# Listing the rows with edges by one-hot products on TensorE instead of a scatter to DRAM, in a graph convolution on 8 cores

## The diff under test

- The 56 scatters, the list in DRAM and both readings of it are gone. Per window of 1,024 rows (8 tiles, 4 batches) PE makes the running ranks of the marked rows, DVE splits a rank into slot and group and makes two one-hot tensors, and PE multiplies them into `ps_idx`; DVE adds that to `row_sum` and copies the closed groups into `row_at`, from which the gathers read.
- Groups 0 to 7 can be gathered once the fifth window is listed, while the stream still runs; the others after the next windows. The ring holds three groups for all; the gathers go in one order from 0 to 12, without branches. A list that needs more than 13 groups takes a branch (`extra_groups`) in the middle.
- x lies in front of each row of `adj`, so that a part is 2,080 numbers and the transposed slice 1,024.
- In the stream DVE adds 6 of the 8 column tiles, PE counts the other two; ACT writes its unused output to SBUF and zeroes no ring; GpSimd zeroes all of it.
- The work on the own rows' `base` comes after DVE's sums of group 0; PE multiplies one own block behind each of the first eight groups.

```diff
+WT = 8
+W = TILES // WT
+WB = WT // B
+BOUND = (1, 3, 4, 6, 8, 9)
+GROUPS = 13
+ALL_GROUPS = TILES
+FIRST_GATHER = 4
+DVE_TILES = 6
+VC = DVE_TILES * P
 H = 4
-HALF = N // H
-GRING = 2
-EARLY = 1 + GRING
-EARLY_BATCHES = 8
-EARLY_TAKEN = BATCHES - 4
+ROW = N + F
+PART = ROW // H
+
+START = (F,) + (0,) * (H - 1)
+V_COLS = (900,) + (960,) * (H - 1)
+GRING = 3
 TRING = 4
-TABLE = OWN + F
-ENTRY = 16
-V_COLS = 960
-PARTS = 2 * H + 1
-SKIP = 16384
+EXTRA_AT = 6
...
-            def load(b):
+            for b in range(BATCHES):
                 if b >= CRING:
 
                     sp.wait_ge(found, (b - CRING + 1) * B)
                     sp.wait_ge(own_added, b - CRING + 1)
+                    sp.wait_ge(c_counted, b - CRING + 1)
                 sp.dma_start(c_ring[:, b % CRING],
-                             table[b * B * P:(b + 1) * B * P, 0:OWN].rearrange("(k p) i -> p k i", p=P))\
+                             own_t[b * B * P:(b + 1) * B * P].rearrange("(k p) i -> p k i", p=P))\
                   .then_inc(c_in[b % CRING], 16)
...
+                if b == CRING:
+                    sp.dma_start(w_t[:], w_t_in).then_inc(const_in, 16)
+                    sp.dma_start(bias[:], b_in.to_broadcast([P, F])).then_inc(const_in, 16)
+                    sp.dma_start(base[:], x_own.rearrange("(r p) f -> p r f", p=P)).then_inc(base_in, 16)
+            for b in range(OWN_BATCHES):
...
-            sp.wait_ge(early_float, 1)
-            sp.wait_ge(scattered, TILES * 16)
-            sp.dma_start(list_buf, list_rows).then_inc(list_in, 16)
...
+            def gather(g):
+                pool.wait_ge(at_ready, max(window_of(g), FIRST_GATHER) + 1)
+                if g >= TRING:
+                    pool.wait_ge(multiplied, g - TRING + 1)
...
                 for h in range(H):
...
+                    if g >= GRING:
+
+                        pool.wait_ge(v_summed, (g - GRING) * H + h + 1)
+                        pool.wait_ge(a_summed, (g - GRING) * H + h + 1)
+                        if h == 0:
+                            pool.wait_ge(x_turned, g - GRING + 1)
                     nc.gpsimd.indirect_dma_start(
-                        out=a_part(g, h), out_offset=None, in_=rest,
-                        in_offset=bass.IndirectOffsetOnAxis(ap=rest_at[:, h, g:g + 1], axis=0),
...
+                        out=a_part(g, h), out_offset=None, in_=rest[h],
+                        in_offset=bass.IndirectOffsetOnAxis(ap=row_at[:, g:g + 1], axis=0),
+                        bounds_check=last_row, oob_is_err=False).then_inc(a_in[a_place(g, h)], 16)
+
...
+            pool.wait_ge(ring_zeroed, GRING * H)
+            for g in range(GROUPS):
+                gather(g)
+                if g == GRING - 1:
+                    pool.wait_ge(own_deg_ready, 1)
+                    nc.gpsimd.tensor_tensor(own_dinv[:], own_deg[:], neg_half[:], ALU.pow).then_inc(own_dinv_ready, 1)
+                if g >= GRING:
+                    root(g - GRING)
+                if g == EXTRA_AT + GRING:
+                    extra_groups(pool, extra_group)
+            for g in range(GROUPS - GRING, GROUPS):
+                root(g)
...
-
                     act.wait_ge(found, k - 1)
-                nc.scalar.activation(unused(k), c_ring[:, (k // B) % CRING, k % B], ACT.Abs,
-                                     accum_out=col_abs[:, k:k + 1]).then_inc(found, 1)
-                if k % B == B - 1 and 1 <= k // B <= (1 + GRING) * H // 2:
-                    if k // B == 1:
-                        act.wait_ge(const_set, 8)
-                    nc.scalar.copy(a_ring[:, k // B - 1], zero[:].to_broadcast([P, HALF])).then_inc(ring_zeroed, 1)
+                nc.scalar.activation(junk[:, k % 2], c_tile(k), ACT.Abs, accum_out=col_abs[:, k:k + 1])\
+                  .then_inc(found, 1)
...
+            def number(w):
+                dve.wait_ge(ranked, w + 1)
+                dve.wait_ge(first_ready, w)
+                nc.vector.tensor_scalar(rank[:], ps_rank[:, 0:WT], first_rank[:, w:w + 1], None, ALU.add)\
+                  .then_inc(rank_ready, 1)
+                nc.vector.tensor_scalar(first_rank[:, w + 1:w + 2], ps_rank[:, WT:WT + 1], first_rank[:, w:w + 1],
+                                        float(closed(w) * P if w + 1 < W else 0), ALU.add, ALU.max)\
+                  .then_inc(first_ready, 1)
+                dve.wait_ge(rank_ready, w + 1)
+                nc.vector.tensor_scalar(rank_slot[:], rank[:], P - 1, None, ALU.bitwise_and).then_inc(split_ready, 1)
+                nc.vector.tensor_scalar(rank_group[:], rank[:], 7, None, ALU.arith_shift_right).then_inc(split_ready, 1)
+                if w >= 1:
+
+                    dve.wait_ge(indexed, w)
+                dve.wait_ge(split_ready, 2 * w + 2)
+                nc.vector.tensor_tensor(group_hot[:], group_no[:].unsqueeze(1).to_broadcast([P, WT, ALL_GROUPS]),
+                                        rank_group[:].unsqueeze(2).to_broadcast([P, WT, ALL_GROUPS]), ALU.is_equal)\
+                  .then_inc(group_hot_made, 1)
+                nc.vector.tensor_tensor(slot_hot[:], slot_rank[:].unsqueeze(1).to_broadcast([P, WT, P]),
+                                        rank_slot[:].unsqueeze(2).to_broadcast([P, WT, P]), ALU.is_equal)\
+                  .then_inc(hot_ready, 1)
+                dve.wait_ge(group_hot_made, w + 1)
+                dve.wait_ge(number_ready, w + 1)
+                nc.vector.tensor_tensor(group_hot[:], group_hot[:],
+                                        marked_no[:, w * WT:(w + 1) * WT].unsqueeze(2).to_broadcast([P, WT, ALL_GROUPS]),
+                                        ALU.mult).then_inc(hot_ready, 1)
+
+            def list_rows(w):
+                dve.wait_ge(indexed, w + 1)
+                new = slice(closed(w - 1) if w else 0, closed(w))
+                nc.vector.tensor_tensor(row_sum[:], row_sum[:], ps_idx, ALU.add).then_inc(sum_ready, 1)
+                dve.wait_ge(sum_ready, w + 1)
+                nc.vector.tensor_copy(row_at[:, new], row_sum[:, new]).then_inc(at_ready, 1)
...
+                w, step = b // WB - 1, b % WB
+                if w >= 0:
+                    if step == 0:
+                        mark(w)
+                    if step == 1:
+                        number(w)
+                    if step == 2:
+                        list_rows(w)
...
+            nc.vector.tensor_scalar(own_deg[:], ps_own_deg, 1.0, None, ALU.add).then_inc(own_deg_ready, 1)
+
+            def own_base():
+                dve.wait_ge(own_deg_ready, 1)
...
+            for g in range(GROUPS):
+                sum_part(g, 0)
+                sum_part(g, 1)
+                sum_part(g, 2)
+                if g == 0:
+                    sum_part(g, 3)
+                    own_base()
+                    add_bias(g)
+                else:
+                    add_bias(g)
+                    sum_part(g, 3)
+                scale(g)
+                if g == EXTRA_AT:
+                    extra_groups(dve, extra_group)
...
+            def rank_rows(w):
+
+                pe.wait_ge(mark_ready, w + 1)
+                if w >= 1:
+
+                    pe.wait_ge(rank_ready, w)
+                    pe.wait_ge(first_ready, w)
+                first = w * WT
+                nc.tensor.matmul(ps_rank, ones[:], zeros[:, 0:WT + 1], start=True, stop=False)
+                nc.tensor.matmul(ps_rank[:, 0:WT], before[:], marks[:, first:first + WT], start=False, stop=False)
+                for t in range(1, WT + 1):
+                    done = nc.tensor.matmul(ps_rank[:, t:WT + 1], ones[:], marks[:, first:first + WT + 1 - t],
+                                            start=False, stop=t == WT)
+                done.then_inc(ranked, 1)
+
+            def index_rows(w):
+                pe.wait_ge(hot_ready, 2 * w + 2)
+                if w >= 1:
+
+                    pe.wait_ge(sum_ready, w)
+                for t in range(WT):
+                    done = nc.tensor.matmul(ps_idx, slot_hot[:, t], group_hot[:, t], start=t == 0, stop=t == WT - 1)
+                done.then_inc(indexed, 1)
+
+            def count_columns(tile, tiles, last=False):
+                for r in tiles:
+                    done = nc.tensor.matmul(ps_own_deg[:, r:r + 1], tile[:, r * P:(r + 1) * P], one[:],
+                                            start=False, stop=last and r == tiles[-1])
+                return done
...
+            for g in range(GROUPS - 1):
+                pe.wait_ge(s_ready, g + 1)
+                pe.wait_ge(*t_landed(g))
+                multiply(t_rows(g), support[:, g % 2], range(OT)).then_inc(multiplied, 1)
+                if g < OT:
+                    multiply(own_block[:, g], own_support[:, g], range(OT))
+                if g == EXTRA_AT:
+                    extra_groups(pe, extra_group)
+                make_support(g + 1)
...
-                multiply(t_row(0), last_support[:], (2 * q, 2 * q + 1))
```

(122 more changed lines are left out.)

458 lines of the change are left out of this document (178 added, 280 removed).

## What the kernel has to compute

```python
x = normal (8192, 128)
adj = (bernoulli(0.000244141) or eye) * uniform(0.05, 1)      # (8192, 8192), f32, nearly all zeros
a_hat = adj + eye
dinv = sum(a_hat, axis=1) ** (-0.5)
a_norm = dinv[:, None] * a_hat * dinv[None, :]
support = x @ W.T + b                                         # (8192, 128)
out = layernorm(x + a_norm @ support)                         # no weight, eps 1e-5
```

## Where the time went without the edit

| what | value |
|---|---|
| time, median of 3 (range) | 361.34 us (360.35 to 361.61) |
| the profiled execution, slowest core | span 358.1 us (cores 341.5 to 358.1) |
| busy in the span: PE, DVE, ACT, POOL | 97.6, 175.4, 156.0, 187.0 us |
| moved by DMA | 96.15 MB, mean 268 GB/s |
| of it by the software queue (scatters, gathers) | 11,184 packets, 60.22 MB |
| the chain that ended last | DMA 59%, issue 15%, DVE 8%, PE 6%, ACT 6% |

### Profiler output for the unedited kernel

One profiled execution on the slowest core, in us unless ns is written; L12 is line 12 of the kernel. 1 busy time (PEld: TensorE's weight loads), 2 busy tenths in 40 slices (PEclk: granted clock), 3 DMA queues, 4 the chain that ended last, 5 costly groups with the idle time before them and its releaser, 6 DMA issues.

```text
span 358.1 us, 2865 instructions; the slowest of 8 cores (341.5 to 358.1 us)
## 1 busy us (share of the span) xinstructions
PE 97.6 (27%) x493; PEld 82.4 (23%) x493; DVE 175.4 (49%) x312; ACT 156.0 (44%) x255; POOL 187.0 (52%) x161
## 2 busy tenths in 40 slices
PE   0010110010110630015974325124043152351640
PEld 0000000000000630004964314224043042241420
DVE  0998879879789400127324343334343433434360
ACT  0899857657550100022424644254354442543620
POOL 9759896069888877781605534433434445200030
PEclk9999999999999999999995555565665555555685
DMA  6999999999999000599999999999999999996201
GB/s 156 322 279 306 319 297 323 326 320 321 311 312 292 10 2 2 151 303 327 323 335 332 337 332 337 338 319 342 327 336 339 329 334 338 309 331 259 105 14 46
DMA packets 22471, 96.15 MB, mean 268 GB/s; under 512 B 3773, under 2 KB 6077, under 8 KB 15933
## 3 DMA queue, kind: packets, MB, share of 16 engines
q0 software_dynamic: 11184, 60.22, 50.9%
q1 hardware_dynamic: 11260, 35.65, 31.9%
HBM read 96.89 MB, written 1.44 MB: 275 GB/s over the span
## 4 chain that ended last, share of the span: by engine, by line
DMA 59%; issue 15%; DVE 8%; PE 6%; ACT 6%; POOL 3%; SPq 1%; POOLq 1%; DVEq 0%; ACTq 0%
DMA a_ring<-rest,rest_at 37%; DMA c_ring<-table 16%; DMA own_block<-own_cols 6%; PE ps_out L699 5%; ACT ps_out L418 4%; DVE own_sum L474 3%; DVE parts L572 2%; POOL a_ring L353 2%; ACT a_ring L423 2%; PE ps_out L719 1%; SPq L270 1%; POOL own_dinv L382 0%; DVE base L567 0%; DVE own_sum L534 0%; DVE stats L610 0%
## 5 line engine op out<-in xcount | busy, mean ns | idle before, releaser
L333 POOL DMA_INDIRECT row_list<-own_support,rank_at x56 | 94.5, 1688 | 26.6 <-issue 13.5
L572 DVE TENSOR_REDUCE parts<-a_ring 128x1 f32<-128x960 f32 x52 | 59.4, 1151 | 73.0 <-DMA a_ring<-rest,rest_at 61.3
L353 POOL DMA_INDIRECT a_ring<-rest,rest_at x44 | 43.8, 995 | 85.1 <-ACT a_ring L432 71.4
L432 ACT ACTIVATE a_ring<-a_ring 128x1088 f32<-128x1088 f32 x52 | 57.6, 1108 | 32.0 <-DMA a_ring<-rest,rest_at 31.6
L699 PE MATMUL ps_out<-support,t_ring 128*128 128x128 f32 x192 | 43.0, 415 | 91.2 <-DVE support L593 91.2
L418 ACT ACTIVATE ps_out<-c_ring 128x1024 f32<-128x1024 f32 x55 | 55.9, 1016 | 24.5 <-DMA c_ring<-table 23.4
L474 DVE TENSOR_TENSOR own_sum<-own_sum,c_ring 128x2048 f32<-128x2048 f32 x27 | 61.9, 2293 | 9.3 <-DMA c_ring<-table 9.0
L699 PEld LDWEIGHTS ps_out<-support,t_ring 128*128 128x128 f32 x192 | 40.2, 318 | 93.7 <-issue 93.7
L432 ACT ACT_TABLE_LOAD x13 | 16.7, 1283 | 47.1 <-DMA a_ring<-rest,rest_at 35.1
L657 PE MATMUL ps_rank<-marks,before 128*128 128x2 bf16 x28 | 4.6, 163 | 92.7 <-DVE marks L478 92.7
L439 ACT COPY x_t<-ps_turn 128x128 f32<-128x128 f32 x13 | 3.5, 265 | 58.2 <-issue 33.0
(11 more groups left out here) (87 smaller groups left out, 155.7 us busy)
## 6 DMA issues: line engine op xcount, KB each, us to landing
c_ring<-table SPq DMA_DIRECT2D x28, 1024.0 KB
own_block<-own_cols SPq DMA_DIRECT2D x4, 1024.0 KB, 20.0
row_list<-own_support,rank_at POOLq DMA_INDIRECT x56
a_ring<-rest,rest_at POOLq DMA_INDIRECT x44, 26.7
base<-x_own SPq DMA_DIRECT2D x1, 512.0 KB, 21.3
out<-base SPq DMA_DIRECT2D x4, 128.0 KB, 1.9
row_list<-t_ring SPq DMA_DIRECT2D x1, 448.0 KB
t_ring<-row_list SPq DMA_DIRECT2D x1, 448.0 KB
```

Source lines behind the costliest of these rows:

```text
L333: nc.gpsimd.indirect_dma_start(out=row_list, out_offset=bass.IndirectOffsetOnAxis(ap=rank_at[:, k:k + 1], axis=0), in_=row_entry[:, k], in ...
L353: nc.gpsimd.indirect_dma_start(out=a_part(g, h), out_offset=None, in_=rest, in_offset=bass.IndirectOffsetOnAxis(ap=rest_at[:, h, g:g + 1], ...
L432: nc.scalar.activation(share, share, ACT.Copy, accum_out=parts[:, g, H + h:H + h + 1]).then_inc(done, 1)
L572: nc.vector.tensor_reduce(parts[:, g, h:h + 1], a_part(g, h)[:, 0:V_COLS], AX_X, ALU.add).then_inc(done, 1)
```

## On the chip

Faster: a run takes 8.0% less time than it did.

The kernel after takes 333.92 us (median of four runs, 331.65 to 336.9) against 361.48 us before; the ratio is 0.920 (95% interval 0.917 to 0.9235), which is 28.8 us of 361.5. The ratio compares undisturbed executions only (of the four after, those of 333.09 and 331.65 us; in the others the cores of one die ran slower or the whole took over 1.5% longer), so it is a little lower than the quotient of the two medians.

The account below looks back on a forecast made before the run. The prediction took both stages as bound by transfers, with 30 us lost idle between them. It summed 361 - 30 (hole gone) + 9 (new hole) - 1 (small packets) = 339 us, between 331 and 349.

Parts of the forecast that it names:

- The transfers bound both stages: Stream and gathers: DMA engines busy 0.98 of the late stream and 1.00 of the gathers, so transfers set the time.
- the hole that 56 scatters of 1.69 us make: Between stream and first adjacency gather: GpSimd's scatters leave transfers idle from about 116.5 to 146.5 us; 30 us go.
- A new hole of about 9 us: Between the stages: ring of three groups full, DVE sums its first part after the own rows' degrees; 9 us return.
- the case that the stream ends last: Between the stages: 14 us of idle transfers then, against 3 or 4 if it ends well before the ring is full.
- One or two us come back from the scatters' small packets: Transfers: without the scatters' small packets one or two us are saved; the sum takes 1 off.
- The new work in the stream costs nothing: Stream: the prediction gives the list and counting work there no term, so no added time.
- DVE and ACT have room in the second stage: Second stage: DVE busy 33 and ACT 35 of 80 us, so PE's new order and the earlier products cost nothing.
- The rival, a core with over 1,664 rows and so an extra group: Ring, middle: an extra group waits some 40 us, giving about 370 us; chance of a slower kernel 0.03.

## Afterwards

### Why the time fell, and which steps of the prediction held

The main cause is that the 56 scatters, and the early reading of their list, left GpSimd's program ahead of the gathers. Before, the transfers were idle for 29.3 us between the end of the stream and the first gather, because GpSimd still issued scatters until 143.2 us; after, the gap was 3.2 us on the same core and 7.6 us at most. It is shown by putting the delay back: with 74 scatters ahead of the gathers in the new kernel (to tensors that nobody reads), the first gather was issued at 151.8 us and the kernel took 358.4 us, a ratio of 0.999 to the old kernel. With 56 of them it took 334.9 (ratio 0.932); the 18 in between are 23 us of GpSimd and cost 23.9 us. With 74, the idle time between the stages, 32.9 us, was 3.6 us longer than in the old kernel and the first gather 7.3 us later, at the same total, so the list from TensorE, the layout, the ring and the loop without branches together account for 1 to 2% at most, gains and losses among them set off.

Step by step:

- *The transfers bound both stages, and the hole that 56 scatters of 1.69 us make costs 30 us, which goes.* For the hole it held: 29.3 us of idle transfers on core 7 became 3.2. The account of it was incomplete, as 14.2 us of GpSimd's lateness were its wait for the first reading of the list. And the transfers did not bound the second stage of the new kernel: its last product started 14 us after the last gather had landed, against 6 us before.
- *A new hole of about 9 us comes back, because DVE sums its first part only after the own rows' degrees.* The mechanism held; the size was off on core 7, 3.2 us, but not by much on the slowest core of that execution, 7.6 us. The 9 was a value taken between bounds of 3 and 14, so where it came near, that is partly luck. Its bound for the case that the stream ends last, 14 us, did not come up: the last batch was added from 151.6 us, and the ring of three groups went on filling until about 163, so the 12 us of own work were mostly covered. Gathers held back until the list was complete (329.8 us, ratio 0.917) made that hole vanish and another of 7.8 us appear, with no change of the time. The overlap of gathers and stream was therefore worth nothing on balance in this kernel: it let the gathers land earlier, but the own rows' work and with it the first product came later (164 to 179 us instead of 149 to 156), and the loop behind it was bound by its chain of engines. Whether the overlap gains with a shorter chain was not tested.
- *One or two us come back from the scatters' small packets.* Mis-sized: busy transfer time fell by 5.4 us on core 7. 1.1 MB fewer are about 3.4 us at the stream's 327 GB/s. Two variants without overlap, one with the gathers held and one with the 56 scatters put back, had 285.4 and 290.8 us of busy transfer time in the mean of the eight cores, so the scatters can be some 5 us of it.
- *The new work in the stream costs nothing.* This was implied and missed: the stream lost 8.0 us of transfers on core 7 instead of 2.1. PE's counting of two column tiles is not the cause: with DVE adding all tiles the loss at 34 to 50 us was 4.3 us, against 4.6 on the same core. The list's serial steps through DVE and PE, which stand in DVE's order ahead of the next addition, remain as suspects: in that variant the loads waited mostly for DVE's additions (52.2 us from 20 to 100 us). No run took the steps out.
- *DVE and ACT have room in the second stage, so the new order of PE costs nothing.* This step failed. Busy shares say nothing of a chain: after the change the loop over the gathered groups waits from engine to engine, in one group 12.95 us from its product to the next group's, while the transfers of a group take 14.4 us but are three groups ahead. Exchanging two statements of PE, so that the own block's product comes behind the next group's support, gave 325.6 us (ratio 0.908, 0.900 to 0.917), and putting x back behind the transposed slice 326.5 us (0.908, 0.904 to 0.913), each 1.2% or 4 us better than the change as it was made (0.920, 0.917 to 0.9235). The loop from the first product to the last fell from 144.6 us on core 7 to 138.0 and 137.2. A step of 18.2 us in the middle, where the engines pass over the branch for a longer list, is a part of this chain that the prediction did not price either; no run took it out.
- *The rival, a core with over 1,664 rows and so an extra group,* did not come up: every core multiplied 13 groups, and no core's span stands out (322.7 to 335.3 us). Its price of some 40 us for a gather's landing came from no row: on core 7 the median in the ring was 27 us before and 14 to 19 us after, and 40 added to the forecast is 379, not 370.

The sum came out 5 us too high, 339 for 334 (6 by the ratio). On core 7, where 28.2 us went instead of 22: the new hole was sized 6 us too large, busy time fell by 4 us more than foreseen and idle time elsewhere by 2, against 6 us of unforeseen idle time in the stream. That errors of both signs cancelled is luck: the chain that bounds the new loop stands in no term of the sum.

The Trainium skill, DMA: Bandwidth & Descriptors, Queues, rings and completion order, says that a DMA engine takes turns between its queues packet by packet. The trace agrees in kind: while gathers of 8.3 KB rows ran beside it, the stream of 4 KB rows landed one batch of 1.05 MB every 8.8 us (added from 125.1 and from 151.6 us, three batches apart), 119 of the 327 GB/s. The stream ended 34 us later than before, while the transfers as a whole stayed busy (98 to 162 us at 1.00). How the share depends on the size of the rows no run here shows.

The Trainium skill, GPSIMD Engine Reference, Specifications, says that GpSimd shares its SBUF interfaces with VectorE, with contention when DVE reads two SBUF inputs. The traces fit this: in the old kernel the scatters averaged 1.69 us and took 0.97 once DVE was idle, after 122 us; beside DVE's shorter additions in the new kernel 56 of them averaged 1.36 us. That DVE's shorter additions are the reason was not isolated by a run. The shorter scatters decided an experiment: the 56 alone were over 11 us after the stream, and most of the gain was left standing.

### What to carry to other kernels

Find the stretch in which the bounding engine (here the transfers) is idle, and ask which in-order queue holds back the instruction that would end it; here an indirect DMA kept GpSimd for 1.3 to 2 us with the gap behind it, and for the same 1.3 us whether it moved 64-byte entries or rows of 8 KB. A wait in the middle of such a queue delays everything behind it as well. To prove it, put the delay back in the new kernel in a known dose, and check that the time follows it one for one. When such a hole closes, look at once at the loop behind it for a chain through several engines: here the order of two PE statements was worth 4 us, although every engine was idle half of the time.

### What the hardware showed that was not expected

- A core's transfers ran well above the 332 GB/s of the steady stretch once the transfers of its neighbour had ended. Cores 2 and 3 of the kernel after, 298 to 307 us:

```profile
298.00:307.00 9.00, 4.73 (x19) 4.09 (x19) 5.15 (x8) 5.25 (x12) 0.54 (x1) 0.52 0.01 3
```

```profile
298.00:307.00 9.00, 4.34 (x19) 3.89 (x19) 5.33 (x9) 4.11 (x8) 0.69 (x2) 0.69 1.01 423
```

  From 180 to 240 us, with both at work, core 3 moved 332 GB/s. Core 7 rose to 420 GB/s when core 6 had ended and core 1 to 399 when core 0 had; with the gathers held until the list was complete, core 3 moved 426 GB/s while core 2 was down to 20. So the two cores of such a pair seem to share a limit, and idle transfers of one help the other; the traces show the coincidence in several runs, but no run tested it.
- The eight products of a group (16 records) took 3.75 us where the granted clock was at 0.5, its lower level of 1.2 GHz, and 2.06 us (the first group on core 7, at 174.0 us) where it was at 1.0. In a chain that waits between its products PE stays slow for most groups, so the short product of the chain is dear.
